# A single-core block of recurrent attention and routed experts: another order of its tiles over the memory banks, and final sums in four banks

### Which function is being tuned?

```python
x = L0_attn_x
x = x + _layernorm(attn(_layernorm(x)))
x = x + _layernorm(moe(_layernorm(x)))

def attn(x):     # f, g, q, k, v from x; S is the state per head
    S = f[..., :, None] * S + k[..., :, None] * v[..., None, :]
    o = einsum('bhk,bhkv->bhv', q, S)
    ...          # gate, root mean square norm per head, @ Wo

def moe(x):
    topk_w, topk_idx = top_k(softmax(x @ gate_w.T), 2)
    ...          # weights divided by their sum, cw = weight per token and expert
    y = sum over e of cw[:, e] * ((silu(x @ we_gate[e]) * (x @ we_up[e])) @ we_down[e])
    return y + (silu(x @ sw_gate) * (x @ sw_up)) @ sw_down
```

### What does the change do?

ORDER is new throughout. JOBS gives banks of the recurrence to tiles from s3 on instead of from d8 on, runs s9 to s11 later, and puts s12 to s15 behind d38. The sums of the four chunks go to the gate and up banks of the last two tiles instead of to o and w by turns, and no longer wait for an earlier chunk's banks. ScalarE does a small square root ahead of its wait for the first chunk's moments. For the last chunk, VectorE adds tile by tile instead of GpSimd, and the chunk is stored in two parts. Of ORDER, the stretch around the last attention chunk's first steps (L3.1 on) and the end are shown.

```diff
-T3.12 T4.10 R0.4 T5.4 T4.11 T4.12 L3.1 R0.5 R0.6 T5.5 T6.4 L3.2 T6.5 L3.3 T5.6 L3.4 T6.6 T5.7 L3.5
-R1.0 T6.7 T5.8 L3.6 T6.8 T5.9 R1.1 T6.9 T5.10 L3.7 R1.2 L3.8 T5.11 T6.10 T6.11 L3.9 T5.12 L3.10
-T6.12 T7.4 L3.11 T8.4 T7.5 T8.5 T7.6 L3.12 T8.6 T7.7 T8.7 T7.8 L3.13 T7.9 T8.8 L3.14 T8.9 T7.10 T9.0
-T8.10 L3.20 T7.11 T7.12 T10.0 L3.15 T8.11 T11.0 T8.12 L3.16 T9.1 T12.0 T9.2 L3.17 T10.1 T9.3 T13.0
-T10.2 L3.18 T10.3 T9.4 T14.0 L3.19 T10.4 T9.5 T15.0 R1.3 T16.0 T10.5 T9.6 T17.0 T10.6 T9.7 R1.4
-T10.7 T9.8 T10.8 T9.9 R1.5 T10.9 T9.10 R1.6 T10.10 T9.11 T10.11 R2.0 T9.12 R2.1 T10.12 T11.1 T12.1
...
-T50.13 T51.11 T52.7 T51.12 T54.4 T52.8 T52.9 T53.7 T51.13 T54.5 T52.10 T53.8 T54.6 T53.9 T54.7
-T52.11 T53.10 T52.12 T54.8 T52.13 T54.9 T53.11 T54.10 T53.12 T53.13 T54.11 T54.12 F0.1 T54.13 F0.0
-F1.0 F2.0 F3.0 F0.2 F1.1 F0.3 F0.4 F1.2 F0.5 F0.6 F1.3 F2.1 F0.7 F2.2 F1.4 F1.5 F0.8 F1.6 F2.3 F3.1
-F1.7 F2.4 F3.2 F2.5 F1.8 F2.6 F3.3 F2.7 F3.4 F3.5 F2.8 F3.6 F3.7 F3.8
...
+T4.7 L2.16 T5.7 T4.8 L2.17 T6.5 T4.9 L2.18 T4.10 L2.19 T5.8 T6.6 R0.3 T7.5 T5.9 T4.11 T7.6 T4.12
+T5.10 R0.4 T5.11 T5.12 L3.1 R0.5 R0.6 L3.2 L3.3 R1.0 L3.4 R1.1 L3.5 R1.2 L3.6 L3.7 L3.8 L3.9 L3.10
+L3.11 L3.12 L3.13 L3.14 T8.0 L3.15 L3.20 T9.0 L3.16 T11.0 L3.17 T8.1 L3.18 T12.0 T8.2 T8.3 T13.0
+T6.7 L3.19 T14.0 T9.1 T6.8 T8.4 T9.2 T6.9 T15.0 T9.3 T7.7 T16.0 T8.5 T6.10 T9.4 T17.0 T7.8 R1.3 T8.6
...
+T54.4 T51.8 T50.12 T50.13 T53.5 T51.9 T52.7 T53.6 T51.10 T52.8 T54.5 T53.7 T52.9 T51.11 T54.6 T52.10
+T53.8 T51.12 T53.9 T54.7 T52.11 T53.10 T54.8 T52.12 F0.0 T54.9 T53.11 F1.0 T54.10 T53.12 F2.0 F3.0
+T54.11 T54.12 F0.1 F1.1 F0.2 F1.2 F0.3 F0.4 F2.1 F0.5 F1.3 F0.6 F2.2 F1.4 F0.7 F3.1 F2.3 F3.2 F0.8
+F1.5 F2.4 F2.5 F1.6 F3.3 F2.6 F1.7 F3.4 F2.7 F1.8 F3.5 F3.6 F3.7 F2.8 F3.8
 """
...
 
 
 JOBS = """
-P0@0 P1@1 P2@0 P3@1 s0@0 s1@1 s2@0 s3@1 s4@0 s5@1 s6@0 s7@1 s8@0 d0@1 d1@0 d2@1 d3@0 d4@1 d5@0 d6@1
-d7@0 d8@1.s0.o d9@0.s1.o s9@1.s0.o s10@0.s1.o s11@1.s0.o d10@0.s1.o d11@1.s0.o d12@0.s1.o d13@1.s0.o
-d14@0.s1.o s12@1.s0.o d15@0.s1.o d16@1.s0.o d17@0.s1.w d18@1.s0.o s13@0.s1.w d19@1.s0.o d20@0.s1.w
-d21@1.s0.o d22@0.s1.w s14@1.s0.o d23@0.s1.w d24@1.s0.o d25@0.s1.w d26@1.s0.o d27@0.s1.w s15@1.s0.o
-d28@0.s1.w d29@1.s0.o d30@0.s1.w d31@1.s0.o d32@0.s1.w d33@1.s0.o d34@0.s1.w d35@1.s0.o d36@0.s1.w
-d37@1.s0.o d38@0.s1.w
+P0@0 P1@1 P2@0 P3@1 s0@0 s1@1 s2@0 s3@1.s0.o s4@0.s1.o s5@1.s0.o s6@0.s1.o s7@1.s0.o d0@0.s1.o
+d1@1.s0.o s8@0.s1.o d2@1.s0.o d3@0.s1.o d4@1.s0.o d5@0.s1.o d6@1.s0.o d7@0.s1.o d8@1.s0.o d9@0.s1.o
+d10@1.s0.o d11@0.s1.o s9@1.s0.o d12@0.s1.o d13@1.s0.o d14@0.s1.o d15@1.s0.o d16@0.s1.o d17@1.s0.o
+s10@0.s1.w d18@1.s0.o d19@0.s1.w d20@1.s0.o d21@0.s1.w d22@1.s0.o d23@0.s1.w s11@1.s0.o d24@0.s1.w
+d25@1.s0.o d26@0.s1.w d27@1.s0.o d28@0.s1.w d29@1.s0.o d30@0.s1.w d31@1.s0.o d32@0.s1.w d33@1.s0.o
+d34@0.s1.w d35@1.s0.o d36@0.s1.w d37@1.s0.o d38@0.s1.w s12@1.s0.o s13@0.s1.w s14@1.s0.o s15@0.s1.w
...
@@ -404,6 +404,7 @@
         f_scaled = sem("f_scaled")
         fin_made = sem("fin_made")
         out_made = sem("out_made")
+        last_made = sem("last_made")
         out_stored = sem("out_stored")
 
         def atleast(eng, s, value):
@@ -443,6 +444,12 @@
             else:
                 eng.wait_ge({"gate": silu_made, "up": h_made, "ht": ht_lo_made, "down": y_made}[use], n + 1)
 
+
+        final_after = tiles_run[-2:]
+
+        def final_bank(c):
+            return home(final_after[c // 2], "up" if c % 2 else "gate")
+
         block = ctx.enter_context(nc.Block())
 
         @block.sync
@@ -501,9 +508,15 @@
                         sp.wait_ge(og_made, CHUNKS)
                     sp.dma_start(yl[:, a], y_tok[:, chunk(a), :]).then_inc(yl_landed[a], 16)
                 if kind == "F" and s == 8:
-                    sp.wait_ge(out_made, a + 1)
-                    sp.dma_start(out_tok[:, chunk(a), :], x_res[:, chunk(a), :]).then_inc(out_stored, 16)
-            sp.wait_ge(out_stored, 16 * CHUNKS)
+                    if a < CHUNKS - 1:
+                        sp.wait_ge(out_made, a + 1)
+                        sp.dma_start(out_tok[:, chunk(a), :], x_res[:, chunk(a), :]).then_inc(out_stored, 16)
+                    else:
+                        for i in (2, 4):
+                            sp.wait_ge(last_made, i)
+                            t = slice(a * TILES + i - 2, a * TILES + i)
+                            sp.dma_start(out_tok[:, t, :], x_res[:, t, :]).then_inc(out_stored, 16)
+            sp.wait_ge(out_stored, 16 * (CHUNKS + 1))
 
         @block.gpsimd
         def _(pool):
@@ -598,8 +611,8 @@
                     pool.wait_ge(y_made, a + 1)
                     nc.gpsimd.indirect_dma_start(
                         yrows, bass.IndirectOffsetOnAxis(ap=dest[:, slot:slot + 1], axis=0), yb[:, slot, :], None).then_inc(y_stored[xi % XG_RING], 16)
-                if kind == "F" and s == 7:
-                    pool.wait_ge(fin_made, a + 1)
+                if kind == "F" and s == 7 and a < CHUNKS - 1:
+                    pool.wait_ge(fin_made, (a + 1) * TILES)
                     nc.gpsimd.tensor_tensor(x_res[:, chunk(a), :], fin[:, a], x_res[:, chunk(a), :],
                                             ALU.add).then_inc(out_made, 1)
 
@@ -747,16 +760,17 @@
                                                  scale=xg[:, xi % XG_RING, E:E + 1]).then_inc(y_high, 1)
                 if kind == "F":
                     if s == 4:
+                        if a == 0:
+
+                            root(n_nb[:, 0:1], eps[:])
                         act.wait_ge(f_var, a + 1)
                         root(f_rs[:, chunk(a)], f_mom[:, chunk(a), 1]).then_inc(f_root, 1)
                     if s == 6:
                         act.wait_ge(f_scaled, a + 1)
-                        bank_c = o_ps if a % 2 else w_ps
                         for i in range(TILES):
                             t = a * TILES + i
-                            last = nc.scalar.activation(fin[:, a, i, :], bank_c[:, i * P:(i + 1) * P], ACT.Identity,
-                                                        scale=f_rs[:, t:t + 1], bias=f_nb[:, t:t + 1])
-                        last.then_inc(fin_made, 1)
+                            nc.scalar.activation(fin[:, a, i, :], final_bank(a)[:, i * P:(i + 1) * P], ACT.Identity,
+                                                 scale=f_rs[:, t:t + 1], bias=f_nb[:, t:t + 1]).then_inc(fin_made, 1)
 
         @block.vector
         def _(dve):
@@ -1013,10 +1027,10 @@
                                                            xg[:, xi % XG_RING, E:E + 1], yb[:, xi % YB_RING, :],
                                                            ALU.mult, ALU.add).then_inc(y_made, 1)
                 if kind == "F":
-                    bank_c = o_ps if a % 2 else w_ps
                     if s == 3:
                         dve.wait_ge(y_summed, a + 1)
-                        moments(lambda i: bank_c[:, i * P:(i + 1) * P], f_mom[:, chunk(a), :]).then_inc(f_var, 1)
+                        moments(lambda i: final_bank(a)[:, i * P:(i + 1) * P], f_mom[:, chunk(a), :]
+                                ).then_inc(f_var, 1)
                     if s == 5:
                         dve.wait_ge(f_root, a + 1)
                         link(nc.vector.reciprocal(f_rs[:, chunk(a)], f_rs[:, chunk(a)]))
@@ -1024,6 +1038,11 @@
                                                             f_rs[:, chunk(a)], ALU.mult, ALU.mult))
                         nc.vector.tensor_tensor(f_nb[:, chunk(a)], f_nb[:, chunk(a)], a_sh[:, chunk(a)],
                                                 ALU.add).then_inc(f_scaled, 1)
+                    if s == 7 and a == CHUNKS - 1:
+                        for i in range(TILES):
+                            dve.wait_ge(fin_made, a * TILES + i + 1)
+                            nc.vector.tensor_tensor(x_res[:, a * TILES + i, :], fin[:, a, i, :],
+                                                    x_res[:, a * TILES + i, :], ALU.add).then_inc(last_made, 1)
 
         @block.tensor
         def _(pe):
@@ -1209,24 +1228,17 @@
                                 nc.tensor.matmul(yd[:, 0:E], u_lo, d_hi, start=False, stop=False)
                         last.then_inc(down_done, 1)
                 if kind == "F":
-                    bank_c = o_ps if a % 2 else w_ps
                     if s == 1:
                         if a == 0:
                             pe.wait_ge(y_made, 1 + max(tiles_run.index(f"s{i}") for i in range(NT)))
-                            pe.wait_ge(goes_made, len(BATCH))
-                        if a < 2:
-
-                            use, name = turns.get("ow"[1 - a % 2], [("", "")])[-1]
-                            if use:
-                                pe.wait_ge({"xt": xt_lo_made, "ht": ht_lo_made, "down": y_made}[use],
-                                           NDIS if use == "xt" else tiles_run.index(name) + 1)
-                        atleast(pe, fin_made, a - 1)
```

(63 more changed lines are left out.)

8 lines of the change are left out of this document (added).

### Where does the old version spend its time?

How to read it: one execution, slowest core, us unless ns; L and a number is a source line. 1 busy time by engine, 2 the same in 40 slices (tenths; PEclk the granted TensorE clock), 3 DMA queues, 4 the chain that set the end, 5 groups by cost and what they waited for, 6 DMA issues and landing times.

```text
span 328.4 us, 5186 instructions
## 1 busy us (share of the span) xinstructions
PE 259.9 (79%) x1293; PEld 203.6 (62%) x1293; DVE 216.9 (66%) x628; ACT 166.9 (51%) x356; POOL 163.2 (50%) x230
## 2 busy tenths in 40 slices
PE   0598989699899679987857587999999999981850
...
DVE  3879897996999993785287534566766666550450
...
PEclk9999999989999975557565769999999999995895
DMA  7332232000000000111201321110111111003422
...
DMA packets 22437, 17.55 MB, mean 53 GB/s; under 512 B 3039, under 2 KB 21272, under 8 KB 22408
## 3 DMA queue, kind: packets, MB, share of 16 engines
q1 hardware_dynamic: 19368, 12.33, 13.2%
...
q10 hardware_dynamic: 768, 0.15, 0.3%
...
## 4 chain that ended last, share of the span: by engine, by line
PE 53%; DVE 26%; issue 7%; ACT 5%; DMA 4%; POOL 2%; SPq 1%; POOLq 0%; DVEq 0%; ACTq 0%
PE s_ps L1031 4%; PE b_ps L1178 4%; DVE state L852 4%; PE o_ps L1094 4%; PE a_ps L1182 3%; PE a_ps L1184 3%; DVE s_ps L848 3%; PE a_ps L1207 3%; PE a_ps L1183 3%; PE o_ps L1207 3%; PE b_ps L1180 2%; PE b_ps L1179 2%; DVE stats L776 2%; PE w_ps L1145 2%; PE w_ps L1116 2%
## 5 line engine op out<-in xcount | busy, mean ns | idle before, releaser
L599 POOL DMA_INDIRECT yrows<-raw_down,dest x39 | 40.7, 1043 | 58.0 <-DVE raw_down L1012 49.0
L997 DVE TENSOR_TENSOR h<-h,b_ps 128x344 f32<-128x344 f32 x55 | 27.8, 510 | 31.0 <-ACT h L732 31.0
L583 POOL DMA_INDIRECT rows<-xr,goes x32 | 31.1, 972 | 34.1 <-DVE goes L946 25.0
L732 ACT ACTIVATE h<-a_ps 128x344 f32<-128x344 f32 x55 | 25.1, 457 | 44.6 <-PE a_ps L1184 44.5
L572 POOL TENSOR_TENSOR qs<-state,kfqg 128x512 f32<-128x512 f32 x32 | 40.9, 1280 | 0.0
L1094 PE MATMUL o_ps<-qs,pick_v 128*128 128x512 f32 x64 | 34.7, 638 | 0.7 <-POOL qs L572 0.5
L852 DVE TENSOR_TENSOR_SCAN state<-kfqg,carry,s_ps 128x512 f32<-128x512 f32 x24 | 30.7, 1280 | 0.8
L1001 DVE TENSOR_TENSOR ht_lo<-s_ps,ht_hi 115x384 fp32r<-115x384 f32 x38 | 21.1, 555 | 5.4 <-ACT ht_hi L618 3.7
L848 DVE TENSOR_TENSOR s_ps<-s_ps,kfqg 128x512 f32<-128x512 f32 x32 | 21.9, 686 | 3.7 <-ACT kfqg L670 2.0
L1207 PE MATMUL a_ps<-down,ht_hi 115*128 115x256 f32 (+3 forms) x51 | 19.5, 431 | 4.1 <-DVE ht_lo L1001 3.9
L571 POOL COPY carry<-state 128x1 f32<-128x1 f32 x32 | 5.8, 182 | 33.6 <-DVE state L852 26.5
...
## 6 DMA issues: line engine op xcount, KB each, us to landing
...
yrows<-raw_down,dest POOLq DMA_INDIRECT x39, 2.3
```

Of the source, the lines that this page charges most:

```text
L583: nc.gpsimd.indirect_dma_start(rows, bass.IndirectOffsetOnAxis(ap=goes[:, a, k, i - lo:i - lo + 1], axis=0), xr[:, i, k, :], None).then_in ...
L599: nc.gpsimd.indirect_dma_start(yrows, bass.IndirectOffsetOnAxis(ap=dest[:, slot:slot + 1], axis=0), yb[:, slot, :], None).then_inc(y_store ...
L732: nc.scalar.activation(h[:, a % 2, :], home(name, "gate")[:, 0:FD], ACT.Silu).then_inc(silu_made, 1)
L997: nc.vector.tensor_tensor(h[:, a % 2, :], h[:, a % 2, :], home(name, "up")[:, 0:FD], ALU.mult).then_inc(h_made, 1)
```

### How fast was the old version?

| What | Value |
|---|---|
| Time, median of 3 runs | 332.74 us (331.61 to 334.52) |
| The profiled execution's own time | 330.18 us |
| Its span | 328.4 us |
| TensorE busy | 259.9 us (79%) |
| VectorE busy | 216.9 us (66%) |
| ScalarE busy | 166.9 us (51%) |
| GpSimd busy | 163.2 us (50%) |

### What happened to the run time?

Run time went down by 6.6%.

The changed kernel takes 310.22 us (median of 10 runs, 307.44 to 312.81) where the kernel before takes 332.31 us (10 runs, 328.69 to 334.52). The ratio is 0.9337 with a 95% interval of 0.9296 to 0.9378: 22.1 us less. The profiled execution after took 311.54 us, its span is 309.8 us. The two profiled spans lie 18.6 us apart, less than the medians, because the one after was a long execution of its kernel and the one before a short one.

What follows compares the result with a forecast made beforehand. The prediction took the serial tail and the stretch between recurrence and saturated tiles to matter: 332.7 - 11.5 (tail) - 4 (middle) = 317 us, 8 times in 10 between 307 and 325.

Steps and rivals of the forecast that it cites:

- the tail: After the last gathered tile: four shared tiles hide scatter and gather, and final sums run without bank waits; gain 11 to 12 us.
- the middle: Between recurrence and saturated tiles, 140 to 200 us: six banks pack tiles denser; gain 4 us, minus 6 to plus 14.
- Two terms of the tail: Behind the last product: about 4.2 us to the last add's end; that end at 310.7 us instead of 322.3.
- The early root table: ScalarE's square root table, loaded early: gives nothing, as its 1.28 us load already ran at 295.65 us, off the path.
- The strongest way to end slower: Last attention chunk: TensorE nearly empty, half clock until gathers end, some 12 us displaced work plus slower tiles outweigh tail: 337 us.

### Why was the prediction right in its direction and near in the tail, and low in the middle?

**The outcome and its cause.** The change saves 22.1 us (332.31 to 310.22 us). In the two traces 12.2 us of it lie behind the last tile and 6.4 ahead of it; the rest of the difference of the medians is how the profiled executions lie among the others. The main cause is the new order of the tiles, staggered over the banks that the recurrence leaves. With the whole new tail (four shared tiles last, the new sums) but the old order and banks of the other tiles, the kernel took 339.3 us, 29 us more than the change. Of the orders tried only the new one lets the four tiles go last without a loss. There they cover the last scatter and gather, which is worth 6.3 us: with the last scatter held back until all tiles were done, the kernel after took 316.5 us. The kernel after with ten tiles moved from the recurrence's two banks into the banks of their up products took 330.9 to 336.6 us, no clear gain over the 332 us of the kernel before. The kernel before with the banks alone took 345.3 us, and with the four shared tiles moved last alone 342.4 us; both are slower than it. With the attention's old order and everything else new the kernel took 311.6 us: the attention's order is no part of the gain.

**The tail: forecast 11 to 12 us, measured 12.2.** The prediction said that scatter and gather hide behind the shared tiles and that twelve products follow at 0.86 us without a bank wait, 10.4 us. In the trace they run from 289.61 to 300.17 us, 10.6 us, at the full clock. With the final sums in their new form, and the old list with its four shared tiles moved last, the time was 339.3 us instead of 342.4 with the old sums, so the four banks, the parts and the rest of the sums are worth 3.1 us there. These 3.1 and the 6.3 us of the covered scatter and gather come from runs in different orders; they leave some 3 of the 12.2 us that no run assigns.

**Two terms of the tail were off and partly cancelled, which is luck.** The prediction compared the ends of the last adds and took the saving as 11.6 us; measured so, from the last tile's end, the tail saves 10.1 (26.3 us before, 16.2 after). From the last product to the end of the last add it took 4.2 us; it was 5.6 (300.17 to 305.75). The last chunk's root waited for ScalarE, which normalized the chunk before until 302.33, and a VectorE operation of 0.16 us took 0.93 beside a GpSimd add. Against that, the end after the last add shrank from 6.1 us (322.3 to 328.4) to 4.05 (305.75 to 309.8) with VectorE adding in parts and the last store halved; the prediction counted no saving behind the add, and no run tried the halved store alone.

**The early root table: nothing, as forecast.** Its load runs at 289.25 us, off the path as before; the first root starts at 294.69, just after the moments it needs (294.65). No run tried it alone.

**The middle: forecast 4 us, measured 6.4 in the traces, and reaching further than it was put.** The prediction expected six banks to pack tiles denser between 140 and 200 us, against tiles taken out of the last attention chunk's chain that come later. Both show in the trace. From 135 to 160 us TensorE ran 30 matmuls after the change and 80 before, at a granted clock of 0.50 and 0.57, and by 160 us 6 tiles had ended instead of 9: that is the price. From 160 to 198 us it ran 186 instead of 116, and the 15th tile ends at 198.2 us before and at 197.8 after. So up to there the two terms nearly cancel: in ended tiles nothing is gained, and in matmuls run since the start the lead is 30. The gain then goes on where the prediction had put none: by 219 us 24 tiles have ended instead of 21, and the lead is 53 matmuls. The step that missed is this term's size and its end, not its direction. Its 4 us had no row behind them; the pace of the old tiles, 8.1 us for a pair between 197 and 206 us, was not read from the trace. After the change a tile ends every 2.1 to 2.5 us there. TensorE's busy time from 140 to 200 us hides all this: its 41.6 us after hold 221 matmuls, its 42.6 before 185. The forecast of 317 us was 6.8 us too high; 2.4 lie in the middle and 0.7 in the tail, and most of the rest is how the profiled executions lie among the others.

**The strongest way to end slower did not happen.** The prediction feared a half clock to the end of the gathers. The granted clock is 0.50 from 140 to 160 us, but 0.76 from 160 to 180, 0.83 to 200 and 1.00 from 200 on, as the tiles come dense again. Before the change it was 0.59 from 140 to 180 us and 0.73 to 200. Where TensorE did stand idle, the price showed: with the last scatter held back, it was busy 2.0 of the 7.4 us ahead of the gathered sums, then had a granted clock of 0.50, the lower of its two levels, for 5.5 us, in which a pair of product passes took 1.71 us instead of 0.86. The Trainium skill, "TensorE: Matmul & The Clock Gate", section "What's actually happening", says that an idle array falls to half its clock, 1.2 GHz of 2.4; the trace agrees, 1.71 being twice 0.86.

**The banks.** With the transposes of ten tiles put into the banks of their up products, in the new order, TensorE waited 15.8 us for VectorE to read transposes before it could write the next product into the same bank; in the kernel after its waits for that read in the stretch are 2.6 us. The Trainium skill, "Perfetto Trace Analysis", section "Matmuls", says that independent groups of products should rotate through different PSUM banks, so that the evacuation of one overlaps the products of the next; these waits agree. The Trainium skill, "Perfetto Trace Analysis", section "Matmul Optimizations", asks that all eight banks be used. Here a run differs: with the recurrence's banks given to the tiles of the old order from the fourth shared tile on, the kernel took 345.3 us instead of 332. Its pairs then met in one bank: TensorE waited 14.4 us for a tile's last VectorE operation instead of 7.3, about half of the loss. In these runs it counted whether the order reaches a bank again only after it has been read.

**What stays open.** How much of the 6.4 us belongs to the stagger and how much to the banks can't be divided. The banks alone in the old order lose 13 us; the new order with ten tiles off the recurrence's banks is 23.4 us longer than the change in the traces, but it puts both transposes of a tile into one bank, which the kernel before did not. An order scheduled anew for the old banks was not tried, nor one scheduled anew with only the four tiles moved last.
